# Attention's first row scores, the order of the fused stage, and the fp8 stage's lead in a three-stage kernel

**Profile.** How to read it: one execution, slowest core, us unless ns; L and a number is a source line. 1 busy time by engine, 2 the same in 40 slices (tenths; PEclk the granted TensorE clock), 3 DMA queues, 4 the chain that set the end, 5 groups by cost and what they waited for, 6 DMA issues and landing times. The chain is left out here.

```text
span 1002.3 us, 14054 instructions
## 1 busy us (share of the span) xinstructions
PE 811.5 (81%) x4732; PEld 389.1 (39%) x4732; DVE 824.7 (82%) x1265; ACT 680.7 (68%) x1145; POOL 320.3 (32%) x512
## 2 busy tenths in 40 slices
PE   7203076588999999999778999999999999998655
PEld 3002054345666666666522333332333233322122
DVE  5988877489999999999566888889888988887774
ACT  3668658536678787786835777776777677767465
POOL 4342400300244334334343333333333333333123
PEclk9755597599999999999967999999999999999867
DMA  8403140000010110011940322232332232000077
GB/s 298 173 1 104 64 167 3 0 1 1 1 32 2 32 33 6 28 32 30 127 66 1 72 41 41 42 42 41 42 41 41 41 41 41 2 2 2 18 205 114
DMA packets 49528, 51.91 MB, mean 52 GB/s; under 512 B 7600, under 2 KB 38320, under 8 KB 48944
## 3 DMA queue, kind: packets, MB, share of 16 engines
q1 hardware_dynamic: 44080, 46.42, 19.8%
q0 software_dynamic: 5376, 4.59, 3.0%
HBM read 34.34 MB, written 16.25 MB: 50 GB/s over the span
## 5 line engine op out<-in xcount | busy, mean ns | idle before, releaser
L1382 DVE TENSOR_REDUCE mem<-ps 128x2 f32<-128x1024 f32 x256 | 305.6, 1221 | 63.6 <-PE ps L1115 58.5
L976 ACT ACTIVATE mem<-ps 128x512 f32<-128x512 f32 x512 | 280.7, 612 | 108.4 <-PE ps L1096 105.2
L1096 PE MATMUL ps<-mem 99*128 99x512 bf16 x512 | 181.4, 387 | 6.3 <-ACT mem L976 3.5
L1115 PE MATMUL ps<-mem 96*128 96x512 bf16 x512 | 158.3, 392 | 14.9 <-DVE mem L1382 14.7
L1131 PE MATMUL ps<-mem 128*32 128x512 f32 x1024 | 137.1, 610 | 0.0
L1096 PEld LDWEIGHTS ps<-mem 99*128 99x128 bf16 x512 | 49.1, 97 | 168.4 <-ACT mem L976 108.2
L1286 DVE TENSOR_TENSOR mem<-mem 128x1024 f32<-128x1024 f32 x64 | 82.9, 1296 | 0.0
L1285 DVE TENSOR_TENSOR mem<-mem 128x1024 f32<-128x1024 f32 x64 | 77.9, 1217 | 0.2
L1072 PE MATMUL ps<-mem 128*128 128x128 f32 x512 | 71.7, 283 | 5.5 <-ACT mem L925 5.5
L1115 PEld LDWEIGHTS ps<-mem 96*128 96x128 bf16 x512 | 46.5, 99 | 62.0 <-DVE mem L1382 26.9
L1063 PE MATMUL ps<-mem 128*128 128x512 bf16 x256 | 66.5, 383 | 4.7 <-DVE mem L1350 4.6
(11 more groups left out here) (245 smaller groups left out, 1372.7 us busy)
## 6 DMA issues: line engine op xcount, KB each, us to landing
mem<-q_parts SPq DMA_DIRECT2D x96, 128.0 KB, 4.1
q_parts<-mem SPq DMA_DIRECT2D x24, 256.0 KB, 2.9
mem<-in_x SPq DMA_DIRECT2D x4, 1024.0 KB, 11.9
mem<-in_L_ffn_w_gate SPq DMA_DIRECT2D x4, 1024.0 KB, 14.5
mem<-in_L_ffn_w_up SPq DMA_DIRECT2D x4, 1024.0 KB, 6.7
mem<-in_L_ffn_w_down SPq DMA_DIRECT2D x4, 1024.0 KB, 5.7
out<-mem SPq DMA_DIRECT2D x16, 256.0 KB, 3.1
out<-mem POOLq DMA_DIRECT2D x16, 256.0 KB, 3.6
```

Of the source, the lines that this page charges most:

```text
L976: act.activation(PT[:, g % 2 * TB + n // G, n % G, :], ST[:, BANKS[n], :], ACT.Exp, scale=HD ** -0.5).then_inc(e_ok, 1)
L1096: pe.matmul(ST[:, BANKS[n], :], KS[0:ROWS, d, k, t * P:(t + 1) * P], QS[0:ROWS, d, G * k + j, :], start=True, stop=True).then_inc(st_ps, 1)
L1115: ins = pe.matmul(SM[use(g, c)][:, h, :], QS[0:KROWS, d, G * k + 2 * (c % 2) + h, t * P:(t + 1) * P], KS[0:KROWS, d, k, :], start=True, st ...
L1382: v.tensor_reduce(MX[:, g % 2, 2 * (c % 2):2 * (c % 2) + 2, c // 2:c // 2 + 1], SM[use(g, c)], AX.X, ALU.max, negate=True).then_inc(mx_ok, 1)
```

**Starting point.**

| what | us |
|---|---|
| time, median of 3 runs (range) | 1003.85 (1002.93 to 1006.18) |
| the profiled execution | 1004.22, span 1002.3 |
| busy in the span: TensorE, VectorE, ScalarE, GpSimd | 811.5, 824.7, 680.7, 320.3 |
| fused stage: last weight copy of ScalarE starts | 189.20 |
| first row maximum of attention starts | 503.33 |
| first exponential of attention starts | 537.84 |
| fp8 stage: first scale of a row tile by ScalarE starts | 952.67 |
| granted clock of TensorE (share of full speed), 54 to 88 and 190 to 454 | 0.50, 0.99 |

**Task.**

```python
x = x + masked_graph(ctx_512, layernorm(x), Wq, Wk, gamma)  # sim = QK; top 30% of each row kept; sigmoid; symmetrised
x = x + ffn(layernorm(x), w_gate, w_up, w_down)    # int8-like rows, ternary weights (512 <-> 2048), silu(gate)*up, Hadamard over 2048
x = x + attention(layernorm(x), ctx_512, ctx_512)  # 32 query heads on 8 kv heads, head size 16, softmax over 512
x = x + fp8_product(layernorm(x), weight)          # 512 x 512, rows and weight rounded to e4m3
```

**Modification.** It acts in each of the three blocks.

- Fused stage: `x` of the first batch is loaded ahead of the third and fourth context. The statistics of the similarities are taken in two parts (12 tiles, then 4), part of the statistics of `x` moves behind the first count's update, and the first ternary chunk of the first weight goes ahead of ScalarE's third count. The eight copies of the first weight's transposes go from VectorE to ScalarE. The first of two checks of the worst count goes, together with the extra counts that it guarded. The graph of the first batch is split around the second weight's transposes, and that of the second batch goes behind them.
- FFN and attention: four of the eight row score parts of unit 0 are made in the last full FFN step, in one pair of PSUM banks (the gate's and the up product's). The last tile's down product is made in four parts between the row scores of unit 1, and the tail of the last two tiles is reordered around it.
- fp8 stage: `YV` holds all 16 tiles in place of 4, and ScalarE scales six tiles ahead with no wait for VectorE.

```diff
+            context(0)
+            for w, src in ((WQ, wq), (WK, wk)):
+                sp.dma_start(w, src).then_inc(wqk_ld, 16)
+            context(1)
+            rows(0)
+            context(2)
+            context(3)
+            sp.dma_start(m["GAM"][:, 0:1], gamma.partition_broadcast(P)).then_inc(gam_ld, 16)
+            for b in range(1, B):
+                rows(b)
             for q in range(4):
...
             total(0)
             turned(0, range(4))
-            worst(0)
-            worst(1)
+            worst()
             turned(0, range(4, 8))
             total(1)
+            graph(0, (0, 1))
             turned(1, range(4))
-            graph(0)
+            graph(0, (2, 3))
+            turned(1, range(4, 8))
             graph(1)
-            turned(1, range(4, 8))
             total(2)
             graph(2)
             graph(3)
...
             def counted(k):
-                act.wait_ge(thr_ok, k + 1)
+                act.wait_ge(thr_ok, k + 1 if k == 0 else k + 2)
                 for i in range(SHARED, NT):
+                    if k == 0 and i == SPLIT:
+                        act.wait_ge(thr_ok, 2)
                     act.activation(SGN, SIM[:, i, :], ACT.Sign, bias=nthr[:, i:i + 1], accum_out=signs[:, i:i + 1])
                     ins = act.drain()
                 ins.then_inc(sg_ok, 1)
...
-            magnitudes(0, (0, 1))
+            magnitudes(0, (0, 1, 2))
             counted(0)
-            magnitudes(0, (2,))
+            magnitudes(0, (3,))
+            act.wait_ge(kp_ok, 1)
+            tanhs(range(0, 3))
             counted(1)
-            magnitudes(0, (3,))
+            act.wait_ge(ws_ok, 1)
+            ternary(0, (0,))
             counted(2)
-            act.wait_ge(ws_ok, 1)
-            ternary(0, (0, 1))
+            ternary(0, (1,))
             ternary(0, (2, 3))
+            evacuate(0, range(4))
+            tanhs(range(3, 8))
             magnitudes(1, (0, 1))
-            act.wait_ge(kp_ok, 1)
-            tanhs(range(0, 8))
+            evacuate(0, range(4, 8))
             magnitudes(1, (2, 3))
             tanhs(range(8, NT))
             act.wait_ge(ws_ok, 2)
             ternary(1, (0, 1))
             ternary(1, (2, 3))
+            act.wait_ge(ab, 1)
+            magnitudes(2, (0, 1))
             deviations(0)
-            act.wait_ge(ab, 1)
-            magnitudes(2, (0, 1, 2, 3))
+            magnitudes(2, (2, 3))
             deviations(1)
             act.wait_ge(ws_ok, 3)
             ternary(2, (0, 1))
             deviations(2)
             ternary(2, (2, 3))
             deviations(3)
-            for k in range(2 * NG, 3 * NG):
-                if shared(k):
-                    act.wait_ge(trn, k + 1)
-                    act.activation(dest(2, k % NG), ps[:, 4 + k % 4, :].bitcast(BF16), ACT.Copy).then_inc(ev_a, 1)
+            evacuate(2, range(1, 8, 2))
...
-            for b in range(3):
-                parts(b)
-            pool.wait_ge(var_ok, 1)
-            pool.tensor_tensor(rstd, var, m["NHALF"], ALU.pow).then_inc(rs_ok, 1)
-            parts(3).then_inc(kp_ok, 1)
+            for b in range(B):
+                ins = parts(b)
+            ins.then_inc(kp_ok, 1)
+            for n, few in enumerate((slice(0, SPLIT), slice(SPLIT, NT))):
+                pool.wait_ge(var_ok, n + 1)
+                pool.tensor_tensor(rstd[:, few], var[:, few], m["NHALF"][:, few], ALU.pow).then_inc(rs_ok, 1)
...
             v.tensor_copy(WQT, ps[:, 4, 0:P])
             v.tensor_copy(WKT, ps[:, 4, P:2 * P])
             v.drain().then_inc(wqt, 1)
+            def guess(n):
+
+                few = slice(0, SPLIT) if n == 0 else slice(SPLIT, NT)
+                v.wait_ge(rs_ok, n + 1)
+                v.tensor_tensor(dev[:, few], var[:, few], rstd[:, few], ALU.mult)
+                v.drain()
+                v.scalar_tensor_tensor(out=thr[:, few], in0=dev[:, few], scalar=0.528, in1=mv[:, few, 0],
+                                       op0=ALU.mult, op1=ALU.add)
+                v.drain()
+                v.tensor_scalar(nthr[:, few], thr[:, few], -1.0, None, ALU.mult).then_inc(thr_ok, 1)
+
+            def spread(few):
+
+                v.drain()
+                for i in range(few.start, few.stop):
+                    v.bn_aggr(mv[:, i, :], st[:, i, :])
+                v.drain()
+                v.tensor_scalar(var[:, few], mv[:, few, 1], 1e-30, None, ALU.add).then_inc(var_ok, 1)
+
             ctx_copied(1)
             keys(0)
+            x_stats(0, (0, 1))
             keys(1)
             ctx_copied(3)
...
             keys(3)
             x_stats(1, (2, 3))
             sim_stats(2)
+            spread(slice(0, SPLIT))
+            x_stats(2)
             sim_stats(3)
-            v.drain()
-            for i in range(NT):
-                v.bn_aggr(mv[:, i, :], st[:, i, :])
-            v.drain()
-            v.tensor_scalar(var, mv[:, :, 1], 1e-30, None, ALU.add).then_inc(var_ok, 1)
-            x_stats(2)
-            x_stats(3)
-            v.drain()
-            for i in range(NT):
-                v.bn_aggr(mvx[:, i, :], stx[:, i, :])
-            v.drain()
-            v.tensor_scalar(varx, mvx[:, :, 1], EPS, None, ALU.add).then_inc(xvar_ok, 1)
-            v.wait_ge(rs_ok, 1)
-            v.tensor_tensor(dev, var, rstd, ALU.mult)
-            v.drain()
-            v.scalar_tensor_tensor(out=thr, in0=dev, scalar=0.528, in1=mv[:, :, 0], op0=ALU.mult, op1=ALU.add)
-            v.tensor_scalar(dt, dev, -1.0, None, ALU.mult)
+            spread(slice(SPLIT, NT))
             v.memset(cold, TARGET)
-            v.tensor_scalar(slo, dev, 1.0 / 600, None, ALU.mult)
-            v.tensor_scalar(shi, dev, 1.0 / 40, None, ALU.mult)
-            v.drain()
+            guess(0)
 
             def count(k, own):
 
 
                 for i in range(own):
+                    if k == 0 and i == 3:
+                        guess(1)
                     v.tensor_scalar(CMP[:, i, :], SIM[:, i, :], thr[:, i:i + 1], 0.0, ALU.is_ge, ALU.add,
                                     accum_out=cnt[:, i:i + 1])
                 v.drain()
...
 
             for k in range(COUNTS):
                 if k < COUNTS - 1:
-                    v.tensor_scalar(nthr, thr, -1.0, None, ALU.mult).then_inc(thr_ok, 1)
+                    if k:
+                        v.tensor_scalar(nthr, thr, -1.0, None, ALU.mult).then_inc(thr_ok, 1)
                     count(k, SHARED)
                     if k == 0:
+                        v.tensor_scalar(dt, dev, -1.0, None, ALU.mult)
+                        v.tensor_scalar(slo, dev, 1.0 / 600, None, ALU.mult)
+                        v.tensor_scalar(shi, dev, 1.0 / 40, None, ALU.mult)
+                    advance(k)
+                    if k == 0:
+                        x_stats(3)
+                        v.drain()
+                        for i in range(NT):
+                            v.bn_aggr(mvx[:, i, :], stx[:, i, :])
+                        v.drain()
+                        v.tensor_scalar(varx, mvx[:, :, 1], EPS, None, ALU.add).then_inc(xvar_ok, 1)
+                    if k == 1:
+                        weight_scale(0)
                         x_affine()
-                    if k == COUNTS - 2:
-                        weight_scale(0)
-                    advance(k)
                 else:
                     count(k, NT)
             v.drain()
             limit = int(np.float32(20.0).view(np.int32))
             v.tensor_reduce(bad[:, 0:1], off2, AX.X, ALU.max).then_inc(bad_ok, 1)
-            v.wait_ge(bad_ps, 1)
-            v.tensor_reduce(bad[:, 1:2], ps[:, 0, 0:P], AX.X, ALU.max)
-            v.drain()
-            with v.If(v.value_load(bad[0:1, 1:2].bitcast(I32)) > limit):
-                with v.Fori(0, MORE):
-                    v.drain()
-                    advance(1)
-                    count(1, NT)
-                v.drain()
-            v.drain()
-            v.tensor_reduce(bad[:, 2:3], off2, AX.X, ALU.max).then_inc(bad_ok, 1)
             v.tensor_copy(BEST[:, :, 0], thr)
             v.tensor_scalar(rank, off, -1.0, TOPK - TARGET, ALU.mult, ALU.add)
             v.wait_ge(kd_ok, 16)
...
-                    evacuate(0, i - 2)
-            v.drain()
-            weight_scale(1)
+                if i == NT - 2:
+                    weight_scale(1)
+            v.drain()
             v.wait_ge(iota_ok, 9)
             v.tensor_tensor(PICK, IOTA, rank.rearrange("p (a b) -> p a b", b=1).broadcast_to([P, NT, 9]), ALU.is_equal)
...
             v.drain()
             v.tensor_reduce(cbits, PICK, AX.X, ALU.add)
             v.drain()
-            v.wait_ge(bad_ps, 2)
-            v.tensor_reduce(bad[:, 3:4], ps[:, 1, 0:P], AX.X, ALU.max)
-            v.drain()
-            with v.If(v.value_load(bad[0:1, 3:4].bitcast(I32)) > limit):
...
 
             masked(0)
             masked(1)
-            for at in range(4):
-                evacuate(1, at)
+            masked(2)
+            masked(3)
```

(243 more changed lines are left out.)

10 lines of the change are left out of this document (1 added, 9 removed).

**Estimate beforehand.** VectorE's work, then the third weight's, bounds the fused stage; VectorE's waits for TensorE the seam; VectorE's rounding, with some ScalarE waits, the fp8 stage. 12 + 7 + 3 = 22 us off 1003.85 gives 982, between 973 and 994.

**After the run.** Run time went down by 2.4%.

The changed kernel takes 980.98 us (median of 4 runs, 977.46 to 982.96) against 1004.29 us of the kernel before on the same chip (4 runs, 1002.93 to 1006.18): a ratio of 0.976, 95% interval 0.973 to 0.980. The profiled executions took 980.88 and 1004.22 us, with spans of 978.8 and 1002.3 us, so they stand for the medians.

| stage, us of the span | before | after | difference |
|---|---|---|---|
| fused stage | 190.49 | 180.24 | -10.25 |
| FFN and attention | 762.18 | 754.51 | -7.67 |
| fp8 stage | 49.63 | 44.05 | -5.58 |
| sum | 1002.3 | 978.8 | -23.5 |

A forecast was written before the change was run, and what follows sets the result against it.

The forecast's parts named there:

- 12 us were forecast: Fused stage: the third weight's sum comes about 12 us sooner and most of that reaches the stage's end, counted as 12 us.
- the start of the masks: Fused stage: VectorE's masks should start some 5 us sooner, with work removed and a wait at ScalarE's third count set against it.
- the rounding: Fused stage: VectorE's rounding of the second weight, at 116.00 after 4.22 us of waiting, should start about 6 us sooner.
- the third sum: Fused stage: the third weight's sum, at 153.29, should come about 12 us sooner through earlier rounding and earlier loading.
- eight copies and one check: Fused stage: weight copies of 4.7 us and the first worst-count check of about 2.4 us leave VectorE.
- the ternary chunk: Fused stage: the first chunk, now ahead of ScalarE's third count, costs about 2.5 us of wait, by estimate.
- 7 us were forecast: Seam of FFN and attention: early row maxima and the product in four parts save 7 us, with some TensorE waits staying.
- 5 us of reduces: Seam: four of the eight first row maxima, about 5 us, move into an FFN step where VectorE is mostly idle.
- the 5.07 us hole: Seam: the last product, in four parts, no longer opens this VectorE hole; part of a 2.81 us one goes too.
- TensorE's round trips to ScalarE for the last tile: Seam: these stay after the change, so the forecast counted 7 us there; they got no size of their own.
- 3 us were forecast: fp8 stage: rows six tiles ahead remove VectorE's waits for ScalarE, longest taken as 1.51 us; 3 us by estimate.
- The other side: Fused stage: ScalarE's added work delays threshold rounds beyond VectorE's saving, later loads gain nothing: about 1008 us; slower given 0.03.

**Why the prediction was right, and what it had wrong.**

The forecast was faster by 22 us (982, between 973 and 994); measured 980.98. The main cause is waiting that went at three places, one in each block. In the fused stage the last load of the third FFN weight is issued 11.84 us sooner, and the stage ends 10.25 us sooner. At the seam of FFN and attention VectorE no longer waits for TensorE as before, since half of the first unit's row scores are made early and the last product is cut in four: 7.67 us. In the fp8 stage VectorE no longer waits for ScalarE behind the first pair of tiles: 5.58 us. That the sum came out within 1.5 us is in part luck: two terms that were too small made up for one that was too large.

**Fused stage: 12 us were forecast, 10.25 came.** Two halves make it, and each was run without the other: an early part, which takes work off VectorE's way to its masks, and a late order, which puts all masks and the second weight's transposes ahead of work that used to stand in front of them. With the late order put back the stage ended at 185.42, with the late order alone at 184.21, with both at 180.24, with neither at 190.49. The mechanism was the one foreseen: the third weight can only be loaded when the second one's transposes have freed its buffer, and the masks ahead of the adds, with those transposes ahead of the second batch's graph, bring that load forward. Its last part was issued by 144.77 us before, by 140.10 with the early part alone, by 135.95 with the late order alone and by 132.93 with both. The late order halves the wait in front of the third weight's sum (9.36 to 4.83 us), and the early part starts the second weight's rounding 4.10 us sooner (116.00 to 111.90). The late order also lets ScalarE take the third weight's first magnitudes ahead of a deviation (141.63 us before, 131.47 after); its parts were not run one by one.

The step that failed was the start of the masks: 5 us sooner by forecast, 2.93 measured, and with it the rounding (6 forecast, 4.10 measured) and the third sum (12 forecast, 9.32 measured). The forecast let most of the sum's gain reach the end of the stage; all of it did, and 0.93 us more. What was taken off VectorE behind the threshold rounds, eight copies and one check, was sized well: 7.1 us by the sum, 7.06 measured (33.15 to 26.09 from the rounds' end to the first mask). The rounds themselves were not: they end 4.13 us later, where 2.5 had been allowed for the ternary chunk that now holds up ScalarE's third count. That wait has the size that was allowed (2.57 us in place of 0.22); the rest are terms that the forecast put at nothing. The rounds' first count starts 4.30 us sooner, but from there to their end they took 52.28 us in place of 43.85, which is 8.43 more: 3.87 for the statistics that moved behind the first count (46.91 to 50.78), which cancel nearly all of its earlier start, 2.35 for the wait in the third count, 0.62 for a longer wait in the first (0.83 in place of 0.21), 0.8 for the thresholds of the last four tiles and three small operations that now stand behind the start of that count, and 0.8 spread over the updates.

GpSimd's 12 us pass over `x` is hardly part of these 8.43 us, though it falls beside another update now. After the change it stretches the update behind the third count to 6.5 us (71.24 to 77.76), where the round before took 3.2 (57.16 to 60.34). In the kernel before, it lay beside the first two updates, and the second took 5.3 us (58.42 to 63.73). By an estimate from these rows it cost VectorE 3.3 us after and 3.4 before (2.1 in the second update, and 0.4 in each of three operations of the first that took 0.6 us in place of 0.17). With ScalarE's third count put ahead of the ternary chunk again, in one run, the wait fell to 0.21, the update grew to 7.5, and the stage ended at 179.77, the same within what a stage repeats. What removing that wait is worth stays open, between nothing and the 1.3 us by which the masks then came sooner after the first count.

The Trainium skill says, in "GPSIMD Engine Reference", section "1. Specifications", that GpSimd's SBUF interfaces are shared with VectorE, with contention for VectorE instructions that have two SBUF inputs or run in a two-port mode. The trace agrees: an operation of two inputs on 128x16 took 0.84 us beside the pass and 0.17 in the round before, while the counts, of one input, kept their 0.74. Other one-input operations were slowed as well (a `tensor_scalar` on 128x16 took 0.68 us at 71.69 and 0.18 at 57.41); no row shows in which mode they ran.

**Seam of FFN and attention: 7 us were forecast, 7.67 came.** With the last product made whole again, the stage took 757.66 in place of 754.51, and VectorE's hole returned with 4.35 us: the parts are worth some 2 to 3 us, as kernels that leave this stage alone lie within 1.4 us. With the first four row scores back in the first unit and the tail of the last two tiles in its old order it took 760.26: early rows and tail order together are worth 4.4 to 5.75, and were not parted. The two don't add exactly to 7.67, as without the early rows all the rest of the seam's change gave 1.92. One thing was not foreseen: the new tail order pays only because those rows are gone from the unit. With the rows in the unit and the new order kept, the stage took 764.58, worse than before. Nor are the early rows free, as the forecast had them in a step in which VectorE is mostly idle: that last FFN step, from one reciprocal of VectorE to the next, took 15.95 us (479.01 to 494.96) in place of 14.69 (487.99 to 502.68), and 14.70 with the rows put back in the unit.

The forecast's two sized terms, 5 us of reduces and the 5.07 us hole, add up to what the second unit gained, 10.08 us. It counted 7 because TensorE's round trips to ScalarE for the last tile stay. What took 2.5 us back, in the third unit, was another path: ScalarE's last scaled row waits 4.62 us for GpSimd (1.65 before). ScalarE had the squares ready at 513.7, but GpSimd first runs four operations for the tile before it (512.62 to 516.87) and starts on the last tile's deviation at 517.07. This was read from the trace and not tried in another order. The Trainium skill, "TensorE: Matmul & The Clock Gate", section "Architectural detail: the array is 16× 32×32, not 1× 128×128", calls GpSimd a strict first-in-first-out engine on each of its processors; these rows agree, as the work that had been ready stood 3.3 us behind work issued ahead of it.

**fp8 stage: 3 us were forecast, 5.58 came.** The mechanism was right, the size too small. Of VectorE's five waits for ScalarE, 5.5 us in all, only the first pair's 1.6 is left: 3.9 us gone. The forecast took the last pair's 1.51 for the longest (the first pair's is 1.59) and did not add the waits up; its 3 us was a guess. From the first pair's start to the last one's it now takes 27.98 us in place of 32.52, a gain of 4.54: the 3.9, and 0.44 of a gap in the first pair that the trace puts down to no engine. Another 1.03 us come behind the last pair (15.55 to 14.52). The lead is all that the change does to this block, and the seven kernels that have it took 44.05 to 44.8 us there, against 49.63; that it acts through the waits rests on the traces, as no run took the lead back.

**The other side** that the forecast named, ScalarE holding up the rounds so that nothing is gained (1008 us), was half there: the rounds did end later. But what follows them was bound by VectorE, whose 7 us came off in full.

**What to carry to other kernels.**

When work leaves a stretch, size two things apart: what the stretch no longer does (here right to 0.1 us) and what moved in front of it or beside it (here the larger error). Compare a slow stretch with the same stretch before, too: a pass of another engine that only moved from one round to the next costs nothing new. A transfer that waits for a buffer is brought forward by reordering the consumers that stand ahead of the buffer's release, and here that gain nearly added to the gain of an earlier start. And an order that is tuned around a move goes with the move: kept without it, it cost more here than the move brought.

**What the runs showed of the hardware.**

TensorE's granted clock in the tail behind the last pair differed between the two kernels. The table of busy time by stretch (length, then busy us and instructions of TensorE's matmuls and weight loads, VectorE, ScalarE, GpSimd; granted clock, DMA share, GB/s), before and then after:

```profile
990.80:997.00 6.20, 4.89 (x20) 1.98 (x20) 0.01 (x1) 3.15 (x5) 1.94 (x3) 0.72 0.70 112
```

```profile
968.30:973.50 5.20, 3.33 (x19) 1.46 (x20) 0.04 (x1) 3.06 (x5) 2.59 (x4) 1.00 0.84 141
```

The same last transposes and products (one matmul record is missing after) took 4.89 us at a granted clock of 0.72, which lies between the two levels of 1.2 and 2.4 GHz, and 3.33 at 1.00, the upper one. The last eight matmuls ran 3.50 us as one group before, and 1.03 and 1.04 us as two groups of four after. Ahead of them TensorE had been idle for 2.58 us before and 1.63 after: without VectorE's waits the tiles follow one another more closely. From the first of these transposes to the last product it took 4.89 us before and 3.57 after (990.87 to 995.76, 968.39 to 971.96), which covers the 1.03 us gained behind the last pair. That the longer lead brought this faster tail is argued from the two traces and was not run by itself.
